# A 22-stage transformer kernel: attention groups reordered into blocks of a whole batch row, with the transposes' evacuation shared by two engines

### What is the reference?

```python
# x [16, 128, 128], context [16, 120, 96]; 16 heads; 22 stages in a row
def attention(x, src, wq, wk, wv, wo, bo):        # src: LN(x) (128 keys) or the context (120 keys)
    q, k, v = heads(LN(x) @ wq), heads(src @ wk), heads(src @ wv)
    p = softmax(q @ k.T * d_head ** -0.5)
    return x + merge(p @ v) @ wo + bo
def feed_forward(x): return x + act(LN(x) @ w1 + b1) @ w2 + b2   # act: gelu, or a * gelu(gate)
# block 0: self, cross, gated FF          block 1: thin self, FF, thin cross, FF   (thin: heads of 8)
# block 2: self, cross, gated FF          block 3: 4 layers of self, cross, FF     (others: heads of 64)
```

### Which lines change?

A group now runs as two blocks, each of one batch row: transposes of both pairs, scores of two pairs, weighing of both pairs, then projections (eight q/k chunks in the first block; v, outputs and rows in the second). There are two PSUM buffers for the transposes; the first pair's is evacuated by ACT, the second's by DVE, and these banks serve also as the outputs of weighing and of the projections. There are four score banks, and q, k and v have one SBUF buffer. Scores run two pairs ahead of the transposes. DVE evacuates five q/k chunks and ACT three, as before, but other ones, ACT's behind its exponentials. In thin attentions the values' columns go to four blocks of 32 partitions. The changes of POOL's loop, of a stage's first group and of its last group follow this order and are left out here.

```diff
+ACT_QK, DVE_QK = 3, 5
...
+    def by_act(self, c, first=False):
+
+        return c in ((3,) if self.thin else (3, 5, 7) if first else (5, 6, 7))
...
+    def value_of(self, quad, h):
+
+
+        pair, odd = quad % 4 // 2, quad % 2
+        return (2 * pair + h // 2, self.space * (2 * (h % 2) + odd)) if self.thin else (4 * pair + h, self.space * odd)
...
-        qkT = sb("qkT", [128, 2, CH, 2 * GN])
-        v_sb = sb("v_sb", [128, 2, GB, INNER])
+        qkT = sb("qkT", [128, CH, 2 * GN])
+        v_sb = sb("v_sb", [128, GB, INNER])
...
-        score_ps = [psum(f"score_ps{i}", [128, 4, 128]) for i in range(3)]
-        pT_both = psum("pT_both", [128, 2, 512])
-        pT_ps = [pT_both[:, i, :].rearrange("p (a b) -> p a b", a=4) for i in range(2)]
-        o_ps = psum("o_ps", [128, 512])
-        y_ps = psum("y_ps", [128, 512])
-        qk_ps = psum("qk_ps", [128, 512])
-        def score_bank(q):
-            return score_ps[0 if q % 2 == 0 else 1 + q // 2 % 2]
-        def qk_bank(c):
-            return (qk_ps, o_ps, y_ps, qk_ps, y_ps, o_ps, qk_ps, y_ps)[c]
+            return bank.rearrange("p (q n s) -> p q n s", q=2, s=64)
+        score_ps = [psum(f"score_ps{i}", [128, 4, 128]) for i in range(4)]
+        pT_both = [psum(f"pT_both{pair}", [128, 2, 512]) for pair in range(2)]
+        av_ps = [pT_both[0][:, i, :] for i in range(2)]
+        free_ps = [pT_both[1][:, i, :] for i in range(2)]
+        y_ps, rows_ps = free_ps
+        def qk_bank(a, c):
+            if a.thin:
+                return (free_ps[0], free_ps[1], av_ps[0], flat(score_ps[0]))[c]
+            return (free_ps[0], free_ps[1], av_ps[0], av_ps[1], free_ps[0], free_ps[1],
+                    flat(score_ps[0]), flat(score_ps[1]))[c]
...
-                nc.scalar.activation(dst, pT_both[0:keys, :, :].rearrange("p half (n s) -> p half n s", s=64),
-                                     ACT.Copy).then_inc(pT_ready, 2)
+                nc.scalar.activation(dst, pT_both[0][0:keys, :, :].rearrange("p half (n s) -> p half n s", s=64),
+                                     ACT.Copy).then_inc(act_pT_ready, 2)
...
+                    evacuate_pT(Q, 0, a.keys)
+                    act.wait_ge(pT_in_psum, Q + 4)
+                    for q in range(4, 8):
+                        exponentials(Q + q, q, a.keys)
+                    if on:
+                        for c in range(b.chunks):
+                            if b.by_act(c):
+                                evacuate_qk(b, g + 1 if b is a else 0, c, qk_bank(b, c))
 
                     evacuate_pT(Q + 4, 4, a.keys)
+                    act.wait_ge(pT_in_psum, Q + 8)
                     if on:
-                        exponentials(Q + 8, 8, b.keys)
-                        qk(6)
-                        exponentials(Q + 9, 9, b.keys)
-                    elif not b.gated:
+                        for q in range(8, 12):
+                            exponentials(Q + q, q, b.keys)
+                        if not b.thin:
+                            evacuate_v(b, a.number * 32 + (g + 1) * 4 + 2, 2, free_ps[0])
+                            evacuate_v(b, a.number * 32 + (g + 1) * 4 + 3, 3, free_ps[1])
...
+            def evacuate_pT(Q, q, keys):
+
+                dve.wait_ge(pT_in_psum, Q + 2)
+                dst = pT[0:keys, q % 4:q % 4 + 2, :, :].rearrange("p q h (half s) -> p half (q h) s", half=2)
+                nc.vector.tensor_copy(dst, pT_both[1][0:keys, :, :].rearrange("p half (n s) -> p half n s", s=64))\
+                    .then_inc(dve_pT_ready, 2)
...
+                    if crossing and on:
+                        split_context(two_ahead[1], par)
+                        context_rest(two_ahead[1], par, (nxt if last_pair else a).turn * NG + two_ahead[1])
+                    if not on:
+                        normalise_rows(b.stage, 1, 0)
+                    evacuate_pT(Q + 2, 2, a.keys)
+                    for q in range(4, 8):
+                        row_max(Q + q, q, a.keys)
                     evacuate_out(a, n, 0)
+                    evacuate_out(a, n + 1, 1)
+                    if not on:
+                        last_group(g, b, Q, n, update, stats)
+                        return
+                    qk(0)
+                    inverse_sum(Q + 4, 4)
+                    qk(1)
                     inverse_sum(Q + 5, 5)
                     qk(2)
+                    qk(3)
                     inverse_sum(Q + 6, 6)
+                    qk(4)
                     inverse_sum(Q + 7, 7)
+                    if last_pair and not last and isinstance(nxt, FeedForward):
+                        split_w1(nxt)
+
+                    if two_ahead is not None:
+                        normalise_rows(two_ahead[0], two_ahead[1], two_ahead[2])
+                    evacuate_pT(Q + 6, 6, a.keys)
+                    for q in range(8, 12):
+                        row_max(Q + q, q, b.keys)
+                    evacuate_out(a, n + 2, 2)
+                    evacuate_out(a, n + 3, 3)
+                    evacuate_v(b, v_after, 0, free_ps[0])
+                    inverse_sum(Q + 8, 8)
+                    if b.thin:
+                        evacuate_v(b, v_after + 2, 2, free_ps[1])
                     else:
+                        evacuate_v(b, v_after + 1, 1, free_ps[1])
+                    inverse_sum(Q + 9, 9)
+                    update(0, av_ps[0])
+                    inverse_sum(Q + 10, 10)
+                    if two_ahead is not None:
+                        shape_hT(two_ahead[0], two_ahead[1], av_ps[1])
+                    stats(0)
+                    inverse_sum(Q + 11, 11)
+                    if two_ahead is not None:
+                        split_hT(two_ahead[0], two_ahead[1], par)
+                    update(1, flat(score_ps[3]))
+                    stats(1)
+
...
+                both = pT_both[q // 2 % 2]
...
-            def weigh_values(a, n, q, par):
-
-                pe.wait_ge(pT_ready, n * 2 + 2)
-                pe.wait_ge(outT_ready, n + 1)
+            def weigh_values(a, n, q):
+
+                if q % 4 == 0:
+                    pe.wait_ge(act_pT_ready, n + 2)
+                else:
+                    pe.wait_ge(dve_pT_ready, n + 1)
                 for h in range(4):
                     for odd in range(2):
-                        c, lo = a.head_of(q + odd, h)
-                        m = nc.tensor.matmul(o_ps[lo:lo + a.space, h * S:(h + 1) * S],
-                                             v_sb[0:a.keys, par, q // 4, c * 128 + lo:c * 128 + lo + a.space],
+                        c, lo = a.value_of(q + odd, h)
+                        m = nc.tensor.matmul(av_ps[q // 2 % 2][lo:lo + a.space, a.out_cols(h)],
+                                             v_sb[0:a.keys, q // 4, c * 128 + lo:c * 128 + lo + a.space],
                                              pT[0:a.keys, (q + odd) % 4, h, :], start=True, stop=True)
                 m.then_inc(av_ready, 1)
...
+                    pe.wait_ge(v_ready, v_after)
+                    pe.wait_ge(hT_affine, a.stage * NG + g + 2)
+                    transpose_probs(Q, 0, a.keys)
+                    transpose_probs(Q + 2, 2, a.keys)
+                    scores(a, 2)
+                    pe.wait_ge(y_taken, y_before + 1)
+                    scores(a, 3)
+                    weigh_values(a, n, 0)
+                    weigh_values(a, n + 1, 2)
                     if isinstance(b, FeedForward):
+                        last_group(g, b, Q, n, y_before)
                         return
                     gb = 0 if last else g + 1
                     act_before, dve_before = b.qk_by_act(gb), b.qk_by_dve(gb)
                     def qk(c):
+                        chunk_of_qk(b, 1 - par, c, qk_bank(b, c))
                     pe.wait_ge(hT_ready, a.stage * NG + g + 2)
                     if last:
                         pe.wait_ge(w_split, (nxt.number + 1) * W_PARTS)
                     qk(0)
+                    qk(1)
                     pe.wait_ge(outT_ready, n + 2)
                     qk(2)
+                    if b.thin:
+                        pe.wait_ge(exp_ready, Q + 5)
+                        qk(3)
+                    else:
+                        pe.wait_ge(outT_ready, n + 3)
+                        qk(3)
+                        pe.wait_ge(dve_qk_ready, dve_before + b.qk_count(0))
+                        qk(4)
+                        pe.wait_ge(dve_qk_ready, dve_before + b.qk_count(1))
+                        qk(5)
+                        pe.wait_ge(exp_ready, Q + 5)
+                        qk(6)
+                        pe.wait_ge(exp_ready, Q + 6)
+                        qk(7)
+                    pe.wait_ge(outT_ready, n + 3)
+                    pe.wait_ge(dve_qk_ready, dve_before + DVE_QK)
                     transpose_probs(Q + 4, 4, a.keys)
                     if not b.thin:
+                        pe.wait_ge(act_qk_ready, act_before + b.qk_count(5))
```

(126 more changed lines are left out.)

403 lines of the change are left out of this document (113 added, 290 removed).

### Where does the old version spend its time?

The page is one execution under the profiler, slowest core; times in us unless marked ns, Lnnn a source line. Parts: engine busy times, 40 slices in busy tenths (PEclk is TensorE's granted clock), DMA queues, the critical chain, the costliest instruction groups (busy, mean ns, idle before and its releaser), DMA issues.

```text
span 2926.6 us, 97289 instructions
## 1 busy us (share of the span) xinstructions
PE 2816.0 (96%) x33408; PEld 2523.2 (86%) x33408; DVE 2052.4 (70%) x5244; ACT 2161.4 (74%) x8512; POOL 1331.7 (46%) x1480
## 2 busy tenths in 40 slices
PE   6999999999999999999999999999899999999998
PEld 5998887887888888889988888988789888898888
DVE  5777766676776777667777767777677777777775
ACT  4777767868967777667777577777577777677775
POOL 3444455535534444454444344444344443444332
PEclk9999999998999999999999999999999999999999
DMA  4000000001000000000000000000000000000000
GB/s 111 0 4 3 0 1 12 0 5 33 18 19 1 22 9 0 26 9 1 23 9 16 11 10 0 30 1 18 17 1 22 9 0 23 12 0 1 2 0 16
DMA packets 39469, 36.42 MB, mean 12 GB/s; under 512 B 13008, under 2 KB 33744, under 8 KB 39088
## 3 DMA queue, kind: packets, MB, share of 16 engines
q1 hardware_dynamic: 39216, 33.14, 4.3%
HBM read 32.09 MB, written 1.05 MB: 11 GB/s over the span
## 4 chain that ended last, share of the span: by engine, by line
PE 88%; DVE 5%; issue 3%; ACT 3%; DVEq 0%; DMA 0%; POOL 0%; SPq 0%; ACTq 0%
PE o_ps L1073 15%; PE score_ps L1048 15%; PE y_ps L1086 13%; PE pT_both L1062 9%; PE qk_ps L1017 6%; PE qk_ps L1019 5%; PE qk_ps L1018 5%; PE y_ps L1017 3%; PE o_ps L1017 2%; PE o_ps L1019 2%; PE o_ps L1018 2%; PE y_ps L1019 2%; PE y_ps L1018 2%; PE y_ps L1282 2%; ACT probs L552 2%
## 5 line engine op out<-in xcount | busy, mean ns | idle before, releaser
L435 POOL TENSOR_TENSOR probs<-probs,rinv 128x480 f32<-128x480 f32 (+1 forms) x896 | 901.0, 1014 | 1172.0 <-DVE rinv L785 1171.0
L552 ACT ACTIVATE probs<-score_ps,negmax 128x128 f32<-128x128 f32 (+1 forms) x3584 | 1248.2, 375 | 95.7 <-DVE negmax L780 95.7
L552 ACT ACTIVATION_READ_ACCUMULATOR probs<-score_ps,negmax 128x1 f32 x3584 | 787.8, 220 | 0.0
L780 DVE TENSOR_REDUCE negmax<-score_ps 128x4 f32<-128x480 f32 (+1 forms) x896 | 569.6, 668 | 192.0 <-PE score_ps L1048 189.3
L561 ACT ACTIVATE pT<-pT_both 128x1024 f32<-128x1024 f32 (+1 forms) x448 | 463.5, 1035 | 216.2 <-PE pT_both L1062 215.9
L1048 PE MATMUL score_ps<-qkT 64*128 64x120 f32 (+3 forms) x7168 | 504.5, 281 | 15.2 <-ACT probs L552 12.4
L1073 PE MATMUL o_ps<-pT,v_sb 120*64 120x128 f32 (+3 forms) x7168 | 491.2, 279 | 21.2 <-ACT pT L561 11.5
L1073 PEld LDWEIGHTS o_ps<-pT,v_sb 120*64 120x64 f32 (+3 forms) x7168 | 380.6, 133 | 104.2 <-issue 48.3
L1048 PEld LDWEIGHTS score_ps<-qkT 64*128 64x128 f32 (+1 forms) x7168 | 440.9, 189 | 25.7 <-ACT probs L552 9.8
L1086 PEld LDWEIGHTS y_ps<-wo_sb,outT 128*128 128x128 f32 x3328 | 405.3, 192 | 35.9 <-issue 15.9
L1086 PE MATMUL y_ps<-wo_sb,outT 128*128 128x128 f32 x3328 | 410.9, 276 | 11.2 <-issue 6.2
(11 more groups left out here) (139 smaller groups left out, 5059.7 us busy)
## 6 DMA issues: line engine op xcount, KB each, us to landing
w_raw<-L_xattn_w_qkv SPq DMA_DIRECT2D x12, 512.0 KB, 4.3
w_raw<-L_xattn_w_kv SPq DMA_DIRECT2D x8, 384.0 KB, 5.4
wo_sb<-L_xattn_w_sa_o SPq DMA_DIRECT2D x8, 256.0 KB
w_raw<-L_xattn_w_q SPq DMA_DIRECT2D x4, 512.0 KB, 3.9
wo_sb<-L_xattn_w_ca_o SPq DMA_DIRECT2D x8, 256.0 KB
obias<-out_biases SPq DMA_DIRECT2D x1, 1408.0 KB, 14.3
w_raw<-L_xattn_Wq SPq DMA_DIRECT2D x2, 512.0 KB, 4.6
wo_sb<-L_xattn_Wo SPq DMA_DIRECT2D x4, 256.0 KB
```

The lines of the kernel that those rows point to most:

```text
L435: nc.gpsimd.tensor_tensor(p, p, r, ALU.mult).then_inc(probs_ready, 1)
L552: e = nc.scalar.activation(probs[:, q % 4, h, 0:keys], score_bank(q)[:, h, 0:keys], ACT.Exp, bias=negmax[:, q % 4, h:h + 1], accum_out=sum ...
L780: nc.vector.tensor_reduce(negmax[:, q % 4, :], score_bank(q)[:, :, 0:keys], AX.X, ALU.max, negate=True).then_inc(negmax_ready, 1)
```

### How long did it take before?

| what | before |
|---|---|
| median of 3 runs | 2925.57 us (2923.6 to 2931.3) |
| the profiled execution's own time | 2928.36 us |
| its span in the trace | 2926.6 us |
| granted TensorE clock | 0.992 |
| PE, PEld busy | 2816.0 us (96%), 2523.2 us (86%) |
| ACT, DVE, POOL busy | 2161.4 us (74%), 2052.4 us (70%), 1331.7 us (46%) |
| share of PE in the chain that ended last | 88% (DVE 5%, issue 3%, ACT 3%) |
| ACT evacuation of a pair's transposes, 128x1024 | 448 times, 1035 ns each |

### What did the forecast say?

The prediction took PE to bound the kernel in steady state: 2925.6 us, less 114 for fewer changes between kinds of matmul, plus 34 of stall, gives about 2846 us, with a range of 2790 to 2925.

### Did it help?

Change in run time: +1.9%.

| what | before | after |
|---|---|---|
| median | 2928.44 us (4 runs, 2923.6 to 2931.88) | 2985.08 us (4 runs, 2984.29 to 2986.04) |
| ratio to before, 95% interval | | 1.0193 (1.0177 to 1.0209) |
| the profiled execution, its time and its span | 2928.36 us, 2926.6 us | 2985.37 us, 2983.6 us |
| PE, DVE, ACT busy | 2816.0, 2052.4, 2161.4 us | 2780.0, 2412.3, 1919.0 us |
| granted TensorE clock | 0.992 | 0.966 |

The change made the kernel 57 us slower. PE has 36 us less busy time, so the blocks did save work, and 93 us more idle time. The slice view of the page of after shows where: PE's digits and its clock fall to 7 and 8 in slices 7 to 12 (one is 74.6 us), which hold the two thin attentions and the feed-forward between them.

What follows compares the result with a forecast made beforehand.

Steps and rivals of the forecast that it cites:

- PE bounds the kernel, so only PE's own work or new waits of PE move the end: Steady state: PE busy 23.20 of 23.20 us a group; ACT had 5.2 us of slack, DVE 6.4.
- Blocks save about 1.0 us a group by fewer changes between kinds of matmul: PE's rounds: excess of about 0.51 us each, four rounds a group become two, giving 1.0 us a group.
- DVE's two evacuations and its order cost 0.3 us of stall a group: Second block's transposes wait for DVE's fifth q/k evacuation and queued inverse sums: 0.3 us a group, 34 us.
- The gain holds for all 112 groups: All stages: the saving of 1.0 us a group was counted over 112 groups, 114 us.
- The way to the other side: DVE becomes the bound, late row maxima delay softmax: 1.2 us stall a group, about 2948 us; slower given 0.12.
- Stage changes cost about the same: Stage changes: with one buffer for q, k and v, about as costly as before; no term in the sum.

### Why was the prediction wrong?

The kernel was forecast at 2846 us and took 2985 (ratio to before 1.0193, 95% interval 1.0177 to 1.0209). The main cause: in the two thin attentions (heads of 8, 16 of the 112 groups) the block order put the softmax of a block on the path. They went from 330.3 to 398.3 us together, 68 us, and PE's waits in them for POOL's products from 2.4 to 55.0 us; with the pairwise order put back in them alone they took 362.3. The wide attentions (heads of 64) gained only 15.6 us, because DVE's new evacuations delayed the same softmax there. The forecast gain was 80 us and the measured loss 57; by the stage times, with the forecast's 0.7 us a group (1.0 saved less 0.3 of stall) set against them, an estimated 79 us of that difference lie in the thin attentions, 52 in the wide ones and 5 in the feed-forwards.

*PE bounds the kernel, so only PE's own work or new waits of PE move the end.* Right for the wide attentions: 100.00 of 100 us busy before, and again 200.00 of 200 with ACT evacuating both pairs of transposes. For the thin ones the prediction has no row: there PE was busy 94.7% and ACT 89.8% before.

*Blocks save about 1.0 us a group by fewer changes between kinds of matmul.* Right in sum, and the sum came out by luck. With ACT evacuating everything and the blocks kept, PE's wide group is shorter by 0.98 us (sums of start-to-start times of its blocks, us):

| PE work of a wide group | before | after | blocks, ACT evacuates |
|---|---|---|---|
| transposes | 4 x 0.53 | 2 x 1.21 | 2 x 1.02 |
| scores | 4 x 1.04 | 2 x 1.94 | 2 x 1.93 |
| weighing | 4 x 1.02 | 1.97 + 1.90 | 2 x 1.90 |
| q/k chunks | 2 x 3.01 | 6.09 | 5.84 |
| v, outputs, rows | 6.90 | 6.76 | 6.76 |
| sum | 23.28 | 23.02 | 22.30 |

The prediction's parts, two rounds' worth of each, were 0.32 us for the transposes, 0.08 for the scores, 0.24 for weighing and 0.38 for the q/k chunks; by the table they were 0.08, 0.30, 0.28 and 0.18, with 0.14 more in the last row, where nothing was forecast. It had read its parts from the chain that ended last, where the first q/k pass behind the scores has 0.31 us and the next 0.12; from start to start the first one took 0.223 us before (median of 206).

A page of the Trainium skill bears on this: "TensorEngine Tiling (Array Packing)", Key Properties, says that a change of tiling mode drains the engine. The traces show no such drain apart: before, a first q/k pass behind a mere wait, with the same kind of pass ahead of it, took 0.223 us as well (median of 16), against 0.120 for one without a wait.

*DVE's two evacuations and its order cost 0.3 us of stall a group.* The wait was the right one and its size was not: 23.02 - 22.30 = 0.72 us, 0.38 of it at the transposes and 0.25 at the q/k chunks. An evacuation of 1.22 us stands ahead of four row maxima, two outputs and a q/k chunk in DVE's queue, and the inverse sums stand behind them; POOL's four products (3.83 us in one piece) then end after PE has come to the transposes. The 0.3 had no working behind it: the sum counted DVE's work, 19.2 us in 22.2, and not the time of the way from the scores through DVE's queue and POOL to the next transposes. Taking the evacuation off DVE gave back 66 us in the six wide pairs (2315.9 to 2249.7).

*The gain holds for all 112 groups.* This is the step that failed. Thin groups have four q/k chunks where the wide ones have eight, and two v projections for four, so little of PE's work lies between a block's scores and the next transposes. Before, the scores of a later pair were issued behind every single pair's transposes; in blocks the scores wait until both pairs are normalised and transposed, and POOL sits idle 5 to 7 us and then works off four products. What the runs show of it: pairwise order in thin attentions alone gave back 36 us of the 68 (kernel 2947.4 us). ACT in place of DVE evacuating the second pair, with the blocks kept, gave back 15 of them. Leaving out half of ACT's exponentials there took 4 off the kernel, leaving out half of POOL's products on top 56 more, half of DVE's row maxima on top 7. PE's waits then cost a second time: behind them the granted clock fell, 0.81 over 100 us of a thin attention, and the scores took 3.11 us at the lower of the two levels (1.2 GHz) against 1.72 at the higher (2.4 GHz). Filler matmuls in those waits raised it to 0.95 and gave back 21 us, though PE had more to do. These amounts overlap and are not to be added. The Trainium skill, page "TensorE: Matmul & The Clock Gate", section HAM oscillation, tells of a kernel that waits for DMA between bursts of matmuls, so that each burst starts at the low clock. The trace agrees with it in part: in the thin group from 594.2 us, the half that waited 1.53 and 1.28 us for POOL ran at a granted clock of 0.71, and the half that waited 1.28 us once at 1.00.

*The way to the other side: row maxima queued behind evacuations delay the softmax, 2948 us.* It named the chain, priced it evenly over all groups at 1.2 us, and was given 0.12. The wide groups stalled 0.72 us; the thin ones lost 4.25 us each (68 / 16).

*Stage changes cost about the same.* Roughly: the feed-forwards and their ends took 4.7 us more, and PE waited 15.6 us in 6 waits for the evacuation of v at stage starts, where it had waited 5.9 in 6 before (4.0 for DVE's, 1.9 for ACT's). That the single buffer is the reason was not tried.

With each part where it helps (blocks with ACT evacuating in wide attentions, pairwise order in thin ones) the kernel took 2876.6 us, 0.9827 of before (0.9811 to 0.9843): in wide attentions the blocks were worth their price and DVE's evacuation was not, and in thin ones the blocks were not. The thin attentions are still 10 and 15 us above before (174.8 and 181.0 against 164.7 and 165.6), which no run explains in full; PE waits in them for DVE's evacuation (32.8 us in 19 waits), and DVE was busy 91.1 of 100 us there where it had been busy 70.2 before. The new layout of the values in thin attentions was not put back by itself; weighing a block with it took 1.24 us at the higher clock, where its two pairs took 1.07 each before.

### What carries over to other kernels?

Merging rounds into larger blocks takes away changes between kinds of matmul and also takes away lookahead, the work that is issued ahead while an item is on its way: follow one item from its scores through every in-order queue back to the engine that waits, in each kind of stage, and compare that way with the work that lies between, before counting the gain for all stages. Work moved to an engine with room is paid for by whatever stands behind it in that engine's queue, here a 0.17 us reciprocal on which POOL and PE wait. A stage with a little idle time on TensorE can lose twice, by the wait and by the clock behind it.

### What did the runs show of the hardware?

Two kinds of DVE instructions on SBUF alone grew while POOL was at work: the split of hT (`h_lo`, 128x256, two SBUF inputs) had a median of 426 ns before and 1131 ns after, the row normalisation (`xhat`, 128x128) 341 and 490 ns, with nothing changed in them but when they run. Sorted by what POOL was doing when they started, in after: `h_lo` took 426 ns beside no POOL instruction (median of 59) and 1134 beside a softmax product (103), `xhat` 341 (148) and 1009 (194); the shaping of hT, which reads PSUM, 533 (92) and 515 (60). Summed over the kernel the two took 159 us more of DVE's time, which the prediction's sum has at nothing; the moved evacuations took 273. The row below is from the thin attention of after, during POOL's product of 560.78; POOL's products kept their 1.01 us.

```profile
560.91 1.19 DVE L745 TENSOR_TENSOR h_lo<-hT,h_hi 128x256 fp32r<-128x256 f32 x1
```

The page "SBUF — State Buffer" of the Trainium skill (SBUF: two separate sides) says that DVE, with two SBUF inputs, and GpSimd take a shared pair of ports as a lock for a whole instruction. The trace agrees for `h_lo`: beside a product it took 708 ns more, which is less than one product. No run here took this cost away by itself.
